# Moving a convolution's factor products from GpSimd to VectorE, summing both power halves in TensorE, and sorting tokens eight columns at a time

### What does this kernel compute?

```python
# L0 convolution kernel, with the batch x as C: K[b,h,l] = 2 Re sum_n Ct[b,h,n] * dA[h,n]^l,  l < 512
dtA = A * dt[:, None]
Ct = B[None] * C / (1.0 - dtA / 2) * dt[:, None]
dA = (1.0 + dtA / 2) / (1.0 - dtA / 2)
V = jnp.exp(jnp.log(dA)[:, :, None] * l)
K = 2.0 * jnp.einsum('chn,hnl->chl', Ct, V).real          # 16 x 256 x 512
...
h = concat([K, text_mlp(x_txt)], axis=1)                  # 16 x 384 x 512
h = h + ssd(layernorm(h)); h = h + ternary_ffn(layernorm(h)); h = h + linear_attention(layernorm(h))
...
# last layer, on xt = layernorm(h), 6144 tokens: top 2 of 8 experts
logits = jnp.clip(xt @ gate_w.T, -50.0, 50.0)
top_w, top_idx = jax.lax.top_k(logits, TOP_K)
rw = jax.nn.softmax(top_w, axis=-1)
vals = jnp.einsum('tk,tks->ts', rw, (deltas * sigmoid(importance))[top_idx])   # 4096 sparse deltas of W
contrib = segment_sum((xt[:, cols] * vals).T, rows, num_segments=H)
out = xt @ W.T + contrib.T
h = h + out
```

### What does the change do?

In the convolution stage GpSimd does no tables and no factors any more. VectorE makes all tables, squaring in compact rows with three products instead of four, and in each group makes W (two wide products and a sum) and the two products of V, without their sum; TensorE multiplies both halves of V with W and adds them in PSUM, two matmuls a channel. The signs and the swap of halves that ScalarE copied are built into the tables. The router's VectorE part finds the maxima and their indices for each tile as its logits come, with all its tiles written out instead of in a loop. The sort makes the one-hots of eight columns in three operations, with two buffers of eight. The experts' GpSimd gathers before it scatters, and TensorE transposes the next tile between the second and third of the four matmuls.

```diff
-            pool.wait_ge(squares_ready, 1)
-            for k in range(3):
-                power(pool, wp, ur, ui, 1 << k, *d[4 + k])
-            pool.memset(wp[0][:, 0:1, 0:1], 0.0).then_inc(high_ready, 1)
-            pool.wait_ge(tables, 1)
-            pool.wait_ge(c_loaded, 32)
-
-            def step(g, u, first):
-
-                if not first:
-                    pool.wait_ge(k_ready, g - 1)
-                hs = bass.ds(g * HG, HG)
-                for x, p, o in ((x1, pr, wa), (x2, pi, wb)):
-                    for l in range(L1):
-                        pool.tensor_tensor(o[:, u, :, l, :], x[:, hs, :], p[:, hs, l:l + 1].broadcast_to([P, HG, B]),
-                                           ALU.mult).then_inc(w_made, 1)
-                pool.wait_ge(w_made, 2 * L1 * (g + 1))
-                pool.tensor_tensor(wa[:, u], wa[:, u], wb[:, u], ALU.add).then_inc(w_ready, 1)
-            for g in range(2):
-                step(g, g, True)
-            with pool.Fori(1, GROUPS // 2) as i:
-                for u in range(2):
-                    step(2 * i + u, u, False)
...
-                pe.wait_ge(v_ready, g + 1)
-                pe.wait_ge(w_ready, g + 1)
+                pe.wait_ge(factors_ready, g + 1)
                 if not first:
                     pe.wait_ge(k_copied, g - 1)
                 for h in range(HG):
                     o = psK[u][:, h * 64:h * 64 + 64]
                     r = wa[:, u, h].rearrange("p l c -> p (l c)")
-                    last = pe.matmul(o, v1[:, u, h, :], r, start=True, stop=True)
+                    pe.matmul(o, v1[:, u, h, :], r, start=True, stop=False)
+                    last = pe.matmul(o, v2[:, u, h, :], r, start=False, stop=True)
                 last.then_inc(k_ready, 1)
...
+            def square(o, a):
+                tt(part(flat[0], 0), a[0], a[0], M)
+                tt(part(flat[1], 0), a[1], a[1], M)
+                stt(o[1], a[0], 2.0, a[1], M, M)
+                dve.drain()
+                tt(o[0], part(flat[0], 0), part(flat[1], 0), S)
+                dve.drain()
+
+            def power(r, i, n, b):
+                f = [x[:, 0:TOK * n].rearrange("p (h k) -> p h k", k=n) for x in flat]
+                b_r, b_i = [x.unsqueeze(2).broadcast_to([P, TOK, n]) for x in b]
+                a_r, a_i = r[:, :, 0:n], i[:, :, 0:n]
+                for o, x, y in ((f[0], a_r, b_r), (f[1], a_i, b_i), (f[2], a_r, b_i), (f[3], a_i, b_r)):
+                    tt(o, x, y, M)
+                dve.drain()
+                tt(r[:, :, n:2 * n], f[0], f[1], S)
+                tt(i[:, :, n:2 * n], f[2], f[3], A)
+                dve.drain()
             for k in range(8):
-                times(dve, w, *d[k + 1], *d[k], *d[k], 1)
-            dve.memset(ui[:, :, 0:1], 0.0).then_inc(squares_ready, 1)
+                square(d[k + 1], d[k])
             for k in (1, 2, 3):
-                power(dve, w, tr, ti, 1 << k, *d[k])
-            dve.memset(mark[:, :], 0.0).then_inc(low_ready, 1)
+                power(tr, ti, 1 << k, d[k])
+            for k in range(3):
+                power(ur, ui, 1 << k, d[4 + k])
             for k in range(2):
-                power(dve, w, pr, pi, 1 << k, *d[7 + k])
-
-            y1, y2 = tr, ti
-            dve.wait_ge(swapped, 3)
-            dve.wait_ge(high_ready, 1)
-            ts(ui[:, :, :], ui[:, :, :], sg[:, 0:1], -1.0, M, M)
+                power(pr, pi, 1 << k, d[7 + k])
+            ts(ui[:, :, :], ui[:, :, :], -1.0, None, M)
             ts(pr[:, :, :], pr[:, :, :], sg[:, 0:1], None, M)
             ts(pi[:, :, :], pi[:, :, :], -1.0, None, M)
             dve.drain()
-            dve.memset(sg[:, 0:1], 0.0).then_inc(tables, 1)
+            dve.wait_ge(c_loaded, 32)
 
             def step(g, u, first):
                 if not first:
                     dve.wait_ge(k_ready, g - 1)
-                for h0 in range(0, HG, 8):
-                    hs = bass.ds(g * HG + h0, 8)
-                    for y, q, o in ((y1, ur, v1), (y2, ui, v2)):
-                        tt(o[:, u, h0:h0 + 8].rearrange("p h (i j) -> p h i j", j=16),
-                                  spread(y[:, hs, :], 2, 8), q[:, hs, :].unsqueeze(3).broadcast_to([P, 8, 8, 16]), M)
-                dve.drain()
-                tt(v1[:, u], v1[:, u], v2[:, u], A).then_inc(v_ready, 1)
+                hs = bass.ds(g * HG, HG)
+                for x, p, o in ((x1, pr, wa), (x2, pi, wb)):
+                    last = tt(o[:, u], spread(x[:, hs, :], 2, L1), p[:, hs, :].unsqueeze(3).broadcast_to([P, HG, L1, B]), M)
+                last.then_inc(w_made, 1)
+                for y, q, o in ((tr, ur, v1), (ti, ui, v2)):
+                    tt(o[:, u].rearrange("p h (i j) -> p h i j", j=16),
+                       spread(y[:, hs, :], 2, 8), q[:, hs, :].unsqueeze(3).broadcast_to([P, HG, 8, 16]), M)
+                dve.wait_ge(w_made, g + 1)
+                tt(wa[:, u], wa[:, u], wb[:, u], A).then_inc(factors_ready, 1)
...
+                one = lambda v, d: v[:, bass.ds(s.t(d), 1), :].rearrange("p a e -> p (a e)")
+                if s.live(-3):
+                    dve.wait_ge(logits_ready, s.t(-2))
+                    dve.max(one(top, -3), one(logits, -3)).then_inc(top_ready, 1)
+                if s.live(-4):
+                    dve.wait_ge(top_ready, s.t(-3))
+                    dve.max_index(one(tix, -4), one(top, -4), one(logits, -4))
             stats(s0, 0)
             stats(s0, 1)
-            run_tiles(dve, 0, TILES + 2, U, step, peel=4, drop=3)
+            for t in range(TILES + 4):
+                step(Step(0, t, U, True))
...
-            def step(s):
-                j = s.c // TILES
-                pe.wait_ge(hot_ready, s.t(1))
-                first, last_ = s.static and s.c % TILES == 0, s.static and s.c % TILES == TILES - 1
-                pe.matmul(psS[j][:, :, :].rearrange("p a t -> p (a t)"), ohp[:, s.slot(), :],
-                          oht[:, s.slot(), :, :].rearrange("p a t -> p (a t)"),
-                          start=first, stop=last_, skip_group_check=True).then_inc(hot_used, 1)
-            run_halves(pe, 0, COLS, U, step, TILES)
+            for c in range(COLS):
+                j, g = c // TILES, c // G
+                if c % G == 0:
+                    pe.wait_ge(hot_ready, g + 1)
+                last = pe.matmul(psS[j][:, :, :].rearrange("p a t -> p (a t)"), ohp[:, g % 2, c % G, :],
+                                 oht[:, g % 2, c % G, :, :].rearrange("p a t -> p (a t)"),
+                                 start=c % TILES == 0, stop=c % TILES == TILES - 1, skip_group_check=True)
+                if c % G == G - 1:
+                    last.then_inc(hot_used, 1)
 
...
-            for t in range(TILES):
-                dve.max(top[:, t, :], logits[:, t, :])
-            dve.drain()
-            for t in range(TILES):
-                dve.max_index(tix[:, t, :], top[:, t, :], logits[:, t, :])
             tt(gap[:, 0, :], top[:, :, 1], top[:, :, 0], ALU.subtract).then_inc(gap_ready, 1)
...
-            def step(s):
-                sl, j = s.slot(), s.c // TILES
-                if s.live(-4):
-                    dve.wait_ge(hot_used, s.t(-3))
-                col = lambda v: v[:, bass.ds(s.t(), 1)]
-                ts(ohp[:, sl, :], iop[:, :], col(pf[:, 1, :]), None, ALU.is_equal)
-                ts(oht[:, sl, 0, :], ioe[:, own(j)], col(pf[:, 2, :]), col(ids), ALU.is_equal, ALU.mult)
-                ts(oht[:, sl, 1, :], ioe[:, own(j)], col(pf[:, 2, :]), col(gates), ALU.is_equal, ALU.mult)\
+            for g in range(COLS // G):
+                c, j, sl = slice(G * g, G * g + G), G * g // TILES, g % 2
+                if g >= 2:
+                    dve.wait_ge(hot_used, g - 1)
+                tt(hot[:, sl], spread(ioe[:, own(j)], 1, G), pf[:, 2, c].unsqueeze(2).broadcast_to([P, G, STILES]), ALU.is_equal)
+                tt(ohp[:, sl], spread(iop[:, :], 1, G), pf[:, 1, c].unsqueeze(2).broadcast_to([P, G, P]), ALU.is_equal)
+                dve.drain()
+                tt(oht[:, sl], spread(hot[:, sl], 2, 2), marks[:, c, :].unsqueeze(3).broadcast_to([P, G, 2, STILES]), ALU.mult)\
                     .then_inc(hot_ready, 1)
-            run_halves(dve, 0, COLS, U, step, TILES)
-            dve.wait_ge(hot_used, COLS)
+            dve.wait_ge(hot_used, COLS // G)
...
-                if s.live(-1):
+                if s.static and s.c == STILES:
                     scatter(s, -1)
-                if s.static and s.c == STILES:
                     for i in range(4):
                         pool.wait_ge(stored[i], 16 * len(range(i, STILES, 4)))
-                    for d in range(3):
+                    for d in range(4):
                         gather(s, d)
-                if s.live(3) and not (s.static and s.c < STILES <= s.c + 3):
-                    gather(s, 3)
+                else:
+                    if s.live(3) and not (s.static and s.c < STILES <= s.c + 3):
+                        gather(s, 3)
```

(69 more changed lines are left out.)

### Where does the old version spend its time?

The page is one execution under the profiler, slowest core; times in us unless marked ns, Lnnn a source line. Parts: engine busy times, 40 slices in busy tenths (PEclk is TensorE's granted clock), DMA queues, the critical chain, the costliest instruction groups (busy, mean ns, idle before and its releaser), DMA issues. The chain is left out here.

```text
span 3869.0 us, 67656 instructions
## 1 busy us (share of the span) xinstructions
PE 3125.3 (81%) x22808; PEld 1897.4 (49%) x22928; DVE 2329.7 (60%) x4469; ACT 1369.2 (35%) x2530; POOL 1677.4 (43%) x1808
## 2 busy tenths in 40 slices
PE   0354999898999945999998399999997475599899
PEld 0353555555555522444444266666665474444444
DVE  9653665555556558999996566666654746912121
ACT  0101443444344443777776333333332610011111
POOL 4896544444444414666664011111111014555555
PEclk6555998999899977999999699999998555599999
DMA  1001000000000040111110211111103264255454
GB/s 61 0 0 33 18 21 21 24 24 21 21 24 23 18 157 28 41 41 41 41 43 31 102 45 55 51 50 50 42 34 91 105 226 130 83 177 187 152 183 159
DMA packets 125838, 256.56 MB, mean 66 GB/s; under 512 B 21915, under 2 KB 42027, under 8 KB 122479
## 3 DMA queue, kind: packets, MB, share of 16 engines
q1 hardware_dynamic: 99960, 170.44, 12.8%
q0 software_dynamic: 25664, 82.99, 6.5%
HBM read 147.86 MB, written 100.27 MB: 64 GB/s over the span
## 5 line engine op out<-in xcount | busy, mean ns | idle before, releaser
L2634 PE MATMUL exp_ps<-expert_weights,exp_xT 128*128 x880 | 408.0, 607 | 7.7 <-issue 4.2
L1103 POOL TENSOR_TENSOR ffn_val<-ffn_val,ffn_gate 128x512 f32<-128x512 f32 x192 | 244.0, 1271 | 195.5 <-DVE ffn_val L1218 178.1
L2606 DVE SCALAR_TENSOR_TENSOR exp_result<-exp_ps,gates_of_places,exp_row_pair 128x512 f32<-128x512 f32 x110 | 82.6, 751 | 379.7 <-PE exp_ps L2634 379.7
L481 POOL TENSOR_TENSOR ssd_dA_steps<-ssd_dA,ssd_causal 128x2048 f32<-128x2048 f32 x48 | 187.7, 3911 | 263.8 <-DVE ssd_dA L619 263.8
L262 PE MATMUL tok_ps<-tok_Wa,tok_V 128*128 128x64 f32 x512 | 117.1, 423 | 212.8 <-POOL tok_Wa L243 205.5
L808 PEld LDWEIGHTS ssd_ps<-ssd_x_dt,ssd_mixing_matrix 64*64 64x64 f32 x6144 | 206.3, 137 | 165.7 <-issue 165.7
L1795 PE MATMUL att_ps<-att_x_parts,att_qkv_ternary 128*128 128x384 bf16 x1536 | 272.8, 328 | 2.8 <-DVE att_x_parts L1657 2.5
L2584 ACT ACTIVATE exp_xT<-exp_ps 128x512 f32<-128x512 f32 x110 | 65.7, 597 | 531.9 <-PE exp_ps L2622 531.9
L2634 PEld LDWEIGHTS exp_ps<-expert_weights,exp_xT 128*128 128x128 f32 x880 | 159.9, 191 | 186.2 <-issue 184.4
L808 PE MATMUL ssd_ps<-ssd_x_dt,ssd_mixing_matrix 64*64 64x16 f32 x6144 | 234.1, 210 | 0.0
L799 PE MATMUL ssd_ps<-ssd_out_wT,ssd_YT 128*128 128x512 f32 x384 | 217.1, 649 | 13.0 <-DVE ssd_mixing_matrix L647 12.3
(11 more groups left out here) (396 smaller groups left out, 7247.5 us busy)
## 6 DMA issues: line engine op xcount, KB each, us to landing
h<-ssd_result SPq DMA_DIRECT2D x48, 256.0 KB, 2.0
ffn_h<-h SPq DMA_DIRECT2D x48, 256.0 KB, 2.6
h<-ffn_result SPq DMA_DIRECT2D x48, 256.0 KB, 2.0
att_h<-h SPq DMA_DIRECT2D x16, 768.0 KB, 6.4
att_h_again<-h SPq DMA_DIRECT2D x16, 768.0 KB, 5.3
first_rows<-att_result SPq DMA_DIRECT2D x48, 256.0 KB, 2.1
rt_h<-first_rows SPq DMA_DIRECT2D x48, 256.0 KB, 3.8
first_rows<-rt_xn SPq DMA_DIRECT2D x48, 256.0 KB, 2.0
```

Of the source, the lines that this page charges most:

```text
L481: pool.tensor_tensor(R[:, :, :], dA[:, p, :].unsqueeze(2).broadcast_to([P, HEADS, CH]), spread(u01[:, :], 1, HEADS), ALU.mult).then_inc(R_ ...
L1103: tt(vp[:, s.slot(0, 2), c], vp[:, s.slot(0, 2), c], gp[:, c], ALU.mult).then_inc(product_ready, 1)
L2634: last = pe.matmul(Y[s.slot()][:, :], xT[:, s.slot(0, 2), k, :], wall[:, k, bass.ds(e, 1), :].rearrange("p a n -> p (a n)"), start=(k == 0 ...
```

### How long did it take before?

| What | Before |
|---|---|
| time, median of 3 runs | 3862.37 us (3854.72 to 3873.78) |
| time of the profiled execution | 3870.73 us |
| its span in the trace | 3869.0 us |
| TensorE (PE) busy | 3125.3 us, 81% |
| VectorE (DVE) busy | 2329.7 us, 60% |
| ScalarE (ACT) busy | 1369.2 us, 35% |
| GpSimd (POOL) busy | 1677.4 us, 43% |
| mean granted clock of TensorE | 0.86 |
| granted clock in the convolution's loop, 150 to 320 us | 0.50 |
| tables of the convolution, VectorE | 6 to 112 us |
| sort stage: first scatter of GpSimd, last matmul, first memset of the experts | 3243.0, 3379, 3382.4 us |
| GpSimd's weight additions in the sort stage | 3293.9 to 3341.2 us |

### Faster or slower?

Faster: a run takes 2.9% less time than it did.

The changed kernel takes 3757.49 us (median of 4 runs, 3748.05 to 3763.82); the kernel before takes 3868.07 us beside it (4 runs, 3854.72 to 3882.44). The ratio is 0.9711, with a 95% interval of 0.9668 to 0.9755. The profiled execution took 3763.82 us, with a span of 3762.1 us against 3869.0 us before.

A forecast was written before the change was run, and what follows sets the result against it. The prediction took TensorE's doubled matmuls to bound the convolution loop and GpSimd's weight additions the sort. Gains in convolution, sort and experts summed as 3862 - 18 - 30 - 4 = 3810 us, range 3765 to 3835.

The forecast's parts named there:

- Experts, 4 us forecast: Expert stage, TensorE 94% busy: earlier gathers and interleaved transposes were to give 4 us.
- Convolution, 18 us forecast: Convolution stage: tables 90 us for 112, loop changing its bound but keeping its time; gain 18 us.
- the doubled price: Convolution loop: doubled matmuls were to take TensorE 2 x 117.1 = 234 us at 1.2 GHz.
- Sort, 30 us forecast: Sort stage: 30 us gained out of 38, as GpSimd's additions, until about 3341 us, remain and the stage can't end before.
- The forecast of 59 us for TensorE's 96 matmuls: Sort by eights: TensorE was to need 96 x 0.61 = 59 us, ending near 3335 us.
- The way to slower: Convolution loop: VectorE's 4.4 us and TensorE's 7.3 us don't overlap, 11.7 us a group, 3950 us; chance of slower 0.02.

### Why the time fell by 2.9%, and where the prediction went wrong

Forecast were 3810 us, 3765 to 3835, by gains of 18 us in the convolution, 30 in the sort and 4 in the experts. Measured were 3757.5 us, against 3868.1 for the kernel before. By the two traces the convolution gave 42.0 us, the experts 32.6 and the sort 31.2, of 106.9 in all.

**The main cause** is threefold. In the convolution (42 us) the tables are done 28 us sooner, about half of it by cheaper squares and most of the rest because VectorE no longer works beside GpSimd, and the loop is set by TensorE's 6.8 us a group instead of GpSimd's 7.3 (14 us with its tail). In the sort (31 us) VectorE's part, now made of wide operations, is no longer the last to end. In the experts (33 us) a loop through the gather no longer sets the pace: 4.13 us a tile became 3.87. Runs with parts put back show the third, and what bounds the new loop of the convolution; the rest is read from the traces.

**Experts, 4 us forecast, 32.6 measured: this step failed.** It argued that TensorE was 94% busy there, so that earlier gathers and interleaved transposes had little to give. But the busy share doesn't say what sets the pace. The result of one tile, the scatter, the gather of the tile four later, its landing, its transposes and the matmuls behind them formed a loop that took 12.6 us for three tiles. Only 0.26 us a tile was lost, which hides well in a busy share, and even in the durations: eight matmul records took 3.70 us before and 3.60 after. Yet from the first of 110 results to the last it is 28.3 us; the other 4.3 lie before the first and after the last. With GpSimd's old order (scatter first) put back the kernel took 3759.7 us, with TensorE's old order (transposes first) 3763.3, with both 3784.5; the stage took 457.7, 456.1 and 488.6 us, against 454.0 with neither put back and 486.6 in the kernel before. Either part of the change alone gains about as much as both, since either takes enough out of the loop to bring it under TensorE's own 3.87 us. Why the matmuls then started 0.64 us after the transposes instead of 0.44, though the gather had landed before the transposes began, no run took apart.

**Convolution, 18 us forecast, 42.0 measured: the mechanism was right, two sizes were off.** The tables were to give 22 us (90 for 112) and the loop nothing, of which the forecast took 18 without saying why; they gave 28.0 and 14.0. The forecast said that the loop would pass from GpSimd's 7.3 us a group to TensorE's, at 1.2 GHz, with VectorE's 4.4 us behind; the trace after has TensorE without a gap for 218.7 us at a granted clock of 0.50, and VectorE waiting 80.5 us for it. With one matmul a channel and the halves added by VectorE the kernel took 3703.0 us, 54 us less (its convolution stage was 47 us shorter), and its loop ran at VectorE's 5.4 us a group: TensorE's doubled matmuls were the bound in the changed kernel. But the doubled price, 2 x 117.1 = 234 us, was too high by 15 us. A matmul leaves two records, and records overlap: each lasts 0.42 us, and without a pause 1024 of them took 218.7 us, 0.21 us from one to the next. Sixteen records took 3.7 us in the separate bursts of the loop before and take 3.4 without a pause, so doubling the price counted the start and end of each burst twice, where now there is no pause at all. The tables were put at 90 us and ended at 83.6 (from 111.6). Some 15 us of their gain are the squares in compact rows (28.1 to 13.4 us), in which GpSimd had no part; about 9 more come from the powers, where VectorE took 48.2 us for its share beside GpSimd and now takes 39.1 for both shares. This split is read from the traces; no run took one without the other.

The Trainium skill has the cost of working beside GpSimd in "SBUF — State Buffer", section "Who interferes with whom": a VectorE instruction with two inputs in SBUF contends with a GpSimd instruction that reads SBUF. The trace agrees: a product of 2048 elements took 4.43 us beside GpSimd and 2.28 without it.

**Sort, 30 us forecast, 31.2 measured: right, but on one wrong reading.** GpSimd's weight additions do end the stage: they finish at 3304.2 us, 29 us after VectorE. They also suffered beside the wide operations, as the forecast allowed for: 52.2 us instead of 47.3. That is read from the trace; no run shortened them. Moving the search for the maxima into the routing cost that stage 0.9 us. The forecast of 59 us for TensorE's 96 matmuls was wrong (they kept it busy for 29 us), and cost nothing, since by either figure they end before the additions. It came from a stretch of the old sort in which TensorE seemed busy all the time, 0.61 us a matmul; but VectorE, busy for 18.5 of the same 19 us, was making the columns one by one, and the records, whose ends are modelled, covered the waits. In the new sort a batch of eight matmuls took 2.0 us at 2.4 GHz and 3.75 at 1.2 GHz, and even that is 0.47 us a matmul. The same stretch was used to argue that the clock would stay at 1.2 GHz in the convolution. It did stay there, but this wasn't the evidence for it.

**The way to slower**, engines that don't overlap across the two buffers, at 11.7 us a group, isn't there: a group took 6.8 us, and 5.4 with VectorE as the bound.

### What carries over to other kernels?

An engine that is 94% busy can still be paced by a loop of other engines and a transfer; follow one buffer around, from result to gather to the next result, and divide by the tiles that it spans, before calling a reordering worthless. When such a loop is just above the engine's own pace, one shortening that brings it below gets the whole gain, and a second adds nothing. When work moves, price it at its new engine's steady pace and clock: letting TensorE add two products made this stage 47 us longer than one wide addition on VectorE did.

### What did the runs show of the hardware?

TensorE's clock, first. These are stretches of the new sort (length; busy time of PE, PEld, DVE, ACT, POOL, with instructions; granted clock, DMA share, GB/s):

```profile
3226.00:3230.00 4.00, 3.42 (x16) 3.42 (x17) 3.26 (x4) 0.00 (x0) 3.08 (x4) 0.50 0.04 7
3230.00:3234.00 4.00, 2.79 (x24) 2.61 (x24) 3.59 (x5) 0.00 (x0) 3.09 (x4) 0.98 0.03 3
...
3240.00:3246.00 6.00, 4.45 (x38) 4.10 (x37) 5.85 (x7) 0.00 (x0) 2.43 (x3) 1.00 0.25 48
...
3258.00:3264.00 6.00, 3.75 (x16) 3.48 (x16) 5.92 (x4) 0.00 (x0) 6.00 (x4) 0.50 0.01 1
```

About the end of the first batch of eight matmuls, each with 110 columns, the clock rose to 2.4 GHz, and it stayed there with TensorE 74% busy; it was back at 1.2 GHz after TensorE had waited 4.57 us for VectorE. In the convolution 218.7 us of matmuls with 64 columns, without a gap, left it at 1.2 GHz. The Trainium skill, "TensorE: Matmul & The Clock Gate", section "What's actually happening", has the lower clock as the default state, which activity releases; the convolution's stretch doesn't agree with that, and no run here says what tells the two apart.

At 1.2 GHz the columns hardly mattered: sixteen records with 64 columns took 3.68 us (the convolution with one matmul a channel), and sixteen with 110 took 3.75 (the sort). Beside GpSimd's additions a VectorE comparison of 1024 elements took 2.53 us instead of 1.22, and one of the additions up to 2.49 us instead of 1.51.
